# A graph attention layer: two 0/1 masks per adjacency tile replaced by one weight of two packed float16 parts

**Trace summary.** The page is one execution under the profiler, slowest core; times in us unless marked ns, Lnnn a source line. Parts: engine busy times, 40 slices in busy tenths (PEclk is TensorE's granted clock), DMA queues, the critical chain, the costliest instruction groups (busy, mean ns, idle before and its releaser), DMA issues.

```text
span 268.5 us, 7485 instructions
## 1 busy us (share of the span) xinstructions
PE 255.5 (95%) x3176; PEld 235.4 (88%) x3176; DVE 245.2 (91%) x361; ACT 189.5 (71%) x246; POOL 20.2 (8%) x43
## 2 busy tenths in 40 slices
PE   2999899999999999999999999999999999999992
PEld 2677788999998899999999999999999999999992
DVE  5998999999999999999999999998897999996176
ACT  2779999999968956767737987655529986555231
POOL 1187200000000106000000000000000000000000
PEclk9999999999999999999999999999999999999999
DMA  6999787998889979899998797999995879950002
GB/s 213 402 416 413 269 254 291 355 378 316 291 296 338 314 260 332 248 323 387 384 352 304 269 323 258 319 388 375 305 298 181 272 259 319 320 170 0 2 7 73
DMA packets 24193, 75.67 MB, mean 282 GB/s; under 512 B 1632, under 2 KB 5984, under 8 KB 24032
## 3 DMA queue, kind: packets, MB, share of 16 engines
q1 hardware_dynamic: 24016, 75.06, 79.3%
q10 hardware_dynamic: 144, 0.13, 0.2%
HBM read 73.08 MB, written 2.11 MB: 280 GB/s over the span
## 4 chain that ended last, share of the span: by engine, by line
issue 67%; DVE 12%; PE 10%; ACT 6%; POOL 2%; DMA 1%; POOLq 0%; ACTq 0%; DVEq 0%
DVE v L472 7%; PE ps L813 3%; PE ps L810 3%; ACT fin L359 3%; PE ps L788 2%; ACT cd L373 1%; DMA wp<-in_w_pack 1%; PE ps L798 1%; DVE UV L605 1%; DVE stats L562 1%; POOL tt L772 1%; ACT UV L365 1%; PE ps L851 1%; DVE cd L482 1%; ACT L373 0%
## 5 line engine op out<-in xcount | busy, mean ns | idle before, releaser
L810 PE MATMUL ps<-UV,cd 128*128 128x258 f16 x1024 | 235.1, 272 | 2.9 <-ACT cd L373 2.4
L813 PE MATMUL ps<-UV,cd 128*128 128x129 f16 x2048 | 235.1, 222 | 0.0
L813 PEld LDWEIGHTS ps<-UV,cd 128*128 128x128 f16 x2048 | 199.7, 98 | 13.4
L373 ACT ACTIVATE cd<-v,tie_col 128x2048 f16<-128x2048 bf16 x62 | 123.8, 2021 | 45.4 <-PE ps L813 27.5
L472 DVE SCALAR_TENSOR_TENSOR v<-adj_sb,pcol,q_row 128x1024 bf16<-128x1024 int32 x124 | 153.7, 1277 | 0.0
L810 PEld LDWEIGHTS ps<-UV,cd 128*128 128x128 f16 x1024 | 100.7, 98 | 4.2 <-ACT cd L373 3.3
L482 DVE TENSOR_SCALAR cd<-v 128x2048 f16<-128x2048 int16 x64 | 44.0, 687 | 7.5 <-PE ps L813 6.9
L359 ACT ACTIVATE fin<-H,ewr 128x129 f32<-128x129 f32 x64 | 20.2, 390 | 0.2 <-DVE ewr L594 0.2
L393 ACT ACTIVATE fin<-ps,ab 128x258 f32<-128x258 f32 x24 | 12.4, 518 | 10.5 <-PE ps L813 10.5
L779 POOL PARTITION_ALL_REDUCE bad<-bad x1 | 0.4, 382 | 159.7 <-DVE bad L545 159.7
L798 PEld LDWEIGHTS ps<-wp,hT 128*128 128x128 f32 x64 | 8.3, 193 | 4.0 <-ACT hT L312 2.3
(11 more groups left out here) (100 smaller groups left out, 86.1 us busy)
## 6 DMA issues: line engine op xcount, KB each, us to landing
adj_sb<-in_adj_t SPq DMA_DIRECT2D x64, 1024.0 KB, 5.9
xT<-in_x_t SPq DMA_DIRECT2D x8, 256.0 KB, 6.7
out<-xT SPq DMA_DIRECT2D x7, 256.0 KB, 6.3
x_sb<-in_x_p SPq DMA_DIRECT2D x3, 512.0 KB, 7.0
q_row<-q_dram SPq DMA_DIRECT2D x1, 1536.0 KB, 9.9
x_sb<-in_x_p SPq DMA_DIRECT2D x2, 256.0 KB, 4.0
wp<-in_w_pack ACTq DMA_DIRECT2D x1, 131.0 KB, 3.8
out<-xT SPq DMA_DIRECT2D x1, 128.0 KB, 1.8
```

The lines of the kernel that those rows point to most:

```text
L373: nc.scalar.activation(cd[:, 0, m % SLOTS, :], v[:, m % SLOTS, :], ACT.Sigmoid, bias=tie_col[:, 0:1], scale=STEEP).then_inc(c_ready, 1)
L810: nc.tensor.matmul(ps[:, k, 0:2 * NF], c, UV[:, jt, 0, :], start=(jt == 0), stop=False, skip_group_check=True)
L813: last = nc.tensor.matmul(ps[:, k, 2 * NF:3 * NF], d, UV[:, jt, 1, part * NF:(part + 1) * NF], start=False, stop=(jt == NT - 1), skip_grou ...
```

**Timings so far.**

- time, median of 3: 269.94 us
- the profiled execution: time, span: 270.03 us, 268.5 us
- TensorE matmul busy: 255.5 us, 95% of the span
- TensorE weight load busy: 235.4 us, 88%
- VectorE busy: 245.2 us, 91%
- ScalarE busy: 189.5 us, 71%
- moved by DMA: 75.67 MB, mean 282 GB/s
- granted TensorE clock: 1.0 over the span

**Task.**

```python
def _L0_gnn_ref(node_features, adjacency_matrix, W, b_W, a_vec, b_a):
    h = node_features @ W.T + b_W                       # 4096 x 128
    a1, a2 = (a_vec[:D_OUT], a_vec[D_OUT:])
    e = (h @ a1)[:, None] + (h @ a2)[None, :] + b_a[0]
    e = jnp.where(e > 0, e, 0.2 * e)
    scores = jnp.where(adjacency_matrix > 0, e, jnp.float32(NEG_INF))
    attention = jax.nn.softmax(scores, axis=1)          # 4096 x 4096
    return attention @ h

h = jnp.maximum(_layernorm(x, axis=-1), 0.0)
x = x + _L0_gnn_ref(h, adj, W, b_W, a_vec, b_a)
```

**Patch.** The attention weight of a pair, in units of a row factor, is now max(g, e) with g from the output's row and e from the neighbour, both float32 words that hold two float16 numbers (an upper part and the rest). ScalarE turns an adjacency tile into 0 or a very large bf16 number (ReLU with a scale of 2^120), and VectorE takes max(g, e) and then the minimum with that. The word is read by TensorE as two float16 stationary matrices, every second element of the slot. U is gone; V's high part is multiplied by both parts of the weight and V's low part by the upper one, and all three products go into the same 129 columns of PSUM. The adjacency buffer is released by ScalarE's mask; there are 8 mask slots and 4 weight slots. The row factors on the sums are gone, and b_W is added to x by GpSimd in the prologue instead of by VectorE during the groups. The weight pairs of the first 8 tiles and then of all are packed in the prologue.

```diff
-                            c, d = cd[:, 0, m % SLOTS, col:col + P], cd[:, 1, m % SLOTS, col:col + P]
-                            nc.tensor.matmul(ps[:, k, 0:2 * NF], c, UV[:, jt, 0, :], start=(jt == 0),
-                                             stop=False, skip_group_check=True)
-                            for part in range(2):
-                                last = nc.tensor.matmul(ps[:, k, 2 * NF:3 * NF], d, UV[:, jt, 1, part * NF:(part + 1) * NF],
-                                                        start=False, stop=(jt == NT - 1), skip_group_check=True)
+                            nc.tensor.matmul(ps[:, k, 0:NF], w16[:, m % SLOTS, col:col + P, 1], V[:, jt, 0:NF],
+                                             start=(jt == 0), stop=False, skip_group_check=True)
+                            nc.tensor.matmul(ps[:, k, 0:NF], w16[:, m % SLOTS, col:col + P, 1], V[:, jt, NF:2 * NF],
+                                             start=False, stop=False, skip_group_check=True)
+                            last = nc.tensor.matmul(ps[:, k, 0:NF], w16[:, m % SLOTS, col:col + P, 0], V[:, jt, 0:NF],
+                                                    start=False, stop=(jt == NT - 1), skip_group_check=True)
...
-                def c_part(m):
-                    act.wait_ge(v_ready, 2 * m + 2)
-                    if m >= SLOTS:
-                        act.wait_ge(mm_done, m - SLOTS + 1)
-                    nc.scalar.activation(cd[:, 0, m % SLOTS, :], v[:, m % SLOTS, :], ACT.Sigmoid,
-                                         bias=tie_col[:, 0:1], scale=STEEP).then_inc(c_ready, 1)
+                def mask_part(m):
+                    act.wait_ge(adj_loaded[m % HELD], 16 * (m // HELD + 1))
+                    if m >= MASKS:
+                        act.wait_ge(w_ready, 2 * (m - MASKS) + 2)
+                    nc.scalar.activation(mask[:, m % MASKS, :], adj_sb[:, m % HELD, :], ACT.Relu,
+                                         scale=CONNECTED).then_inc(mask_ready, 1)
...
-                    nc.vector.scalar_tensor_tensor(v[:, m % SLOTS, side * GC:(side + 1) * GC],
-                                                   adj_sb[:, m % HELD, side * GC:(side + 1) * GC],
-                                                   pcol[:, 2 * at + side:2 * at + side + 1],
-                                                   q_ps if m < FROM_PS else q_row[:, group * GC:(group + 1) * GC],
-                                                   ALU.min, ALU.subtract).then_inc(v_ready, 1)
-                def d_part(m):
...
-                    nc.vector.tensor_scalar(cd[:, 1, m % SLOTS, :], v[:, m % SLOTS, :].bitcast(I16),
-                                            float(NOT_CONNECTED), None, ALU.is_lt).then_inc(d_ready, 1)
+                        dve.wait_ge(mask_ready, m + 1)
+                        if m >= SLOTS:
+                            dve.wait_ge(mm_done, m - SLOTS + 1)
+                    nc.vector.scalar_tensor_tensor(w[:, m % SLOTS, side * GC:(side + 1) * GC],
+                                                   g_ps if m < FROM_PS else g_row[:, group * GC:(group + 1) * GC],
+                                                   pairs[:, 1, 2 * at + side:2 * at + side + 1],
+                                                   mask[:, m % MASKS, side * GC:(side + 1) * GC],
+                                                   ALU.max, ALU.min).then_inc(w_ready, 1)
...
                 for c in range(NCH):
                     take_chunk(c)
                     if c == 2:
+                        mask_part(0)
                         weights(0)
-                        products(0, 0)
                     if c == 3:
-                        products(0, 1)
+                        products(0)
                     if c + 2 < NCH:
                         relu_chunk(c + 2)
                     if c == 3:
                         highs(0)
+                    if c == 4:
+                        mask_part(1)
                     if c == 6:
-                        products(1, 0)
-                spread_rows()
-                products(1, 1)
+                        mask_part(2)
+                products(1)
                 highs(1)
                 weights(1)
...
+                mask_part(3)
+                spread_rows()
+                mask_part(4)
+                products(2)
+                highs(2)
+                for m in range(5, NM):
...
+                    mask_part(m)
+                    if m % 2 == 1 and (m + 1) // 2 < NCH:
+                        products((m + 1) // 2)
+                        highs((m + 1) // 2)
+                    if group >= 1 and at in TAKE_AT:
+                        take_sums(group - 1, TAKE_AT.index(at))
...
-                    for k in range(4 * half, 4 * half + 4):
-                        g = GI * group + k
-                        nc.scalar.activation(fin[:, k, :], ps[:, k, 0:2 * NF], ACT.Copy, scale=ab[:, 0, g:g + 1])
-                        nc.scalar.activation(fd[:, k, :], ps[:, k, 2 * NF:3 * NF], ACT.Copy,
-                                             scale=ab[:, 1, g:g + 1]).then_inc(evacuated, 1)
+                    k = slice(4 * half, 4 * half + 4)
+                    nc.scalar.activation(fin[:, k, :], ps[:, k, 0:NF], ACT.Copy).then_inc(taken, 1)
```

More of the change, by code:

```diff
@@ L11 @@
 I32 = mybir.dt.int32
-I16 = mybir.dt.int16
 BF16 = mybir.dt.bfloat16
@@ L23 @@
 SPREAD_MAX = 8.0
[L27 to L33, removed]
+SLOPE_OUT = 1.0 - SLOPE
+CEILING = 40000.0
+FLOOR = 1.0
+UPPER = 0xFFFFE000 - (1 << 32)
+CONNECTED = 2.0 ** 120
 _SETS = ((0, 4), (4, 8), (8, 16), (16, 24), (24, 32))
@@ L60, in gat_layer_kernel @@
     SLOTS = 4
-    EARLY = 2
+    MASKS = 8
     FROM_PS = 2
     STEPS = 7
-    ADD_AT = (4, 7)
-    SCALE_AT = (5, 8)
-    ROWS_AT = (7, 10)
+    TAKE_AT = (1, 2)
+    INVERT_AT = (5, 7)
+    SCALE_AT = (9, 11)
+    ROWS_AT = (9, 11)
+    REST_AT = HELD + MASKS + 2
     SETS = _SETS
@@ L86, in gat_layer_kernel @@
         adj_sb = sb("adj_sb", [P, HELD, 2 * GC], I32)
[L87 to L91, removed]
+        mask = sb("mask", [P, MASKS, 2 * GC], BF16)
+        w = sb("w", [P, SLOTS, 2 * GC], F32)
+        g_row = sb("g_row", [P, N], F32)
+        V = sb("V", [P, NT, 2 * NF], F16)
         H = sb("H", [P, NT, HC], F32)
@@ L109, in gat_layer_kernel @@
         cc = sb("cc", [P, 2], F32)
[L110 to L113, removed]
+        norm = sb("norm", [P, 1], F32)
+        root = sb("root", [P, 1], F32)
         gg = sb("gg", [P, 2], F32)
         st = sb("st", [P, NT, 2], F32)
[L116 to L121, removed]
+        eg = sb("eg", [P, 2, NT], F32)
+        bounded = sb("bounded", [P, 2, NT], F32)
+        upper = sb("upper", [P, 2, NT], F32)
+        pairs = sb("pairs", [P, 2, NT], F32)
+        ev = sb("ev", [P, NT], F32)
+        evr = sb("evr", [P, NT], F32)
         tt = sb("tt", [P, 10], F32)
@@ L174, in gat_layer_kernel @@
         scores_ready = sem("scores_ready")
-        p_ready = sem("p_ready")
-        q_ready = sem("q_ready")
+        exps_ready = sem("exps_ready")
+        bounded_ready = sem("bounded_ready")
+        upper_ready = sem("upper_ready")
+        pairs_ready = sem("pairs_ready")
         rows_spread = sem("rows_spread")
[L178 to L181, removed]
+        g_row_ready = sem("g_row_ready")
+        gT_ready = sem("gT_ready")
+        g_kept = sem("g_kept")
+        g_rest_loaded = sem("g_rest_loaded")
         t_limits = sem("t_limits")
@@ L286, in _ @@
                     load_adj(m)
-                    if m == HELD + 2:
-                        sp.wait_ge(qT_ready, 1)
+                    if m == REST_AT:
+                        sp.wait_ge(gT_ready, 1)
                         for b in range(4):
[L291 to L299, removed]
+                            sp.dma_start(g_dram.rearrange("(g b p) -> b g p", b=4, p=32)[b, :, :],
+                                         gT[32 * b:32 * b + 32, :]).then_inc(g_kept, 16)
+                    if m == REST_AT + 3:
+                        sp.wait_ge(g_kept, 4 * 16)
+                        sp.dma_start(g_row[:, GC:N], g_dram[GC:N].rearrange("(a n) -> a n", a=1).to_broadcast([P, N - GC])
+                                     ).then_inc(g_rest_loaded, 16)
                     if group >= 1 and at == PAIRS - 2:
@@ L342, in weights, with products @@
                         act.wait_ge(shift_ready, 1)
-                    nc.scalar.activation(ew[:, 0, r], st[:, r, T], ACT.Exp, bias=tt[:, 4:5])
-                    nc.scalar.activation(ew[:, 1, r], st[:, r, T], ACT.Exp, bias=tt[:, 5:6],
+                    nc.scalar.activation(eg[:, 0, r], st[:, r, S], ACT.Exp, bias=tt[:, 6:7], scale=-SLOPE_OUT)
+                    nc.scalar.activation(eg[:, 1, r], st[:, r, T], ACT.Exp, bias=tt[:, 4:5],
+                                         scale=SLOPE_OUT).then_inc(exps_ready, 1)
+                    nc.scalar.activation(ev[:, r], st[:, r, T], ACT.Exp, bias=tt[:, 5:6],
```

(161 more changed lines are left out.)

146 lines of the change are left out of this document (49 added, 97 removed).

**After the run.** Change in run time: -18.0%.

| | before | changed |
|---|---|---|
| time, median of 4 | 269.93 us | 221.43 us (220.54 to 221.82) |
| ratio, 95% interval | 1 | 0.820 [0.8187, 0.8212] |
| span of the profiled execution | 268.5 us | 219.0 us |
| first product of the stream | 24.7 us | 31.9 us |
| products: number, columns a block | 3072, 516 | 3072, 387 |

The kernel is faster by 48.5 us.

What follows compares the result with a forecast made beforehand. The prediction took TensorE to bound the stream, DMA close behind, with ScalarE setting group 0. Group 0's end at 77, 48 steps of 2.85 (137) and a 4.5 tail gave 218.5 us of span, about 220 us, range 211 to 238.

Steps and rivals of the forecast that it cites:

- TensorE bounds the kernel before: TensorE's stream: three products of 129 columns a block, about 0.058 us each, 178 us for 1024 blocks; before, matmuls busy 235.1 us.
- The stream runs at 2.85 us a step: Stream of 16-block steps: bound by TensorE at 2.85 us a step, DMA close behind at 2.5 to 2.8 us a transfer.
- The prologue puts the first product at 28 us: Prologue: ScalarE's three added masks, 6 us, against about 3 of products that go, move the first product from near 25 to 28.
- Group 0 is set by ScalarE and ends at 77 us: Group 0: ScalarE's mask pass of 2.02 us plus about 0.95 for products and splits needs nearly 3.0 a step; end at 77.
- The sum: Whole span: 77 to the end of group 0, 137 for 48 steps of 2.85, tail 4.5; 218.5 us, about 220 as time.
- The rival: TensorE's weight loads, stride two, one after another: 3072 at 98 ns take 301 us, kernel about 334; chance of slower 0.06.

**Why the time came out as it did, and where the forecast stood.**

The main cause of the gain is the number of columns that TensorE streams for each block of 128 x 128, 387 instead of 516. With a fourth product of 129 columns put back into the changed kernel and nothing else altered, it took 277.9 us (one run); without it 221.4. So a product of 129 columns a block is worth 56.5 us (1024 blocks x 57.5 ns are 58.9), and everything else in the change together costs 8 us against the kernel before, 269.6 us in those runs. The profiles divide these 8 us: the first product of the stream comes at 31.4 us instead of 24.7, the stream of 516 columns takes 241.1 us instead of 238.7, and the tail is 1.3 us shorter. The longer stream fits a cost of each product beside its columns, four of 129 columns in place of one of 258 and two of 129: when two products of the changed kernel were joined into one of 258, a block took 6 ns less.

The forecast was 220 us, in a range of 211 to 238, and 221.4 was measured. Point by point:

- *TensorE bounds the kernel before; a product of 129 columns takes about 58 ns, so the stream needs 178 us.* Right: 57.5 to 57.7 ns, and 179 us busy. The forecast took this from the pairs of such products in the old trace. With 117 columns a product took 53.2 ns, so it's the columns.
- *The stream runs at 2.85 us a step, with DMA at TensorE's heels.* TensorE does hold the changed kernel: with half the bytes of adjacency it still took 220.6 us, DMA at 0.62 and TensorE never idle from 80 to 200 us. The step was over-sized by 0.07 us: the 48 steps behind group 0 took 133.5 us, 2.78 each, where the forecast had 137. The supply (transfer, mask, weight) is as close as forecast: without the third product the kernel still took 220.4 us, TensorE idling 45 us while the DMA engines stayed at a share of 1.02 and 401 GB/s. Of that time 2.7 us are the clock: the last 80 products took 7.3 us, mostly at 0.50, where 57.5 ns each make 4.6. By this estimate the supply alone would hold the kernel near 217.7 us, about 3 us below what TensorE alone holds it at.
- *The prologue puts the first product at 28 us.* This is the term that was mis-sized most: 31.9 us, a delay of 7 us instead of 3. I had added up ScalarE's extra work and left out what it waits for. The first mask stands ahead of the first exponentials on ScalarE and waited 2.8 us for the first transfer (it starts at 18.8 us), so the packing of the pairs came at 21.1 us; TensorE had nothing to do from 18 to 22 us, its granted clock then fell to 0.52, and the 16 products that spread the packed weights over the partitions took 3.65 us where 16 of the same shape had taken 1.95 in the kernel before. With only that mask moved behind the exponentials the first product came at 26.6 us and the kernel took 218.1 us.
- *Group 0 is set by ScalarE and ends at 77 us.* It ended at 81.7 us, and TensorE set it: it waited in three places only, 3.3 us in all, the last of them before 46 us. The rest is the late start, 16 steps of 2.77 us and a clock of 0.50 at 40 to 42 us, behind the longest of the waits. ScalarE set something else there, the pace of the supply: from 50 to 70 us it was busy for 19.9 of the 20 us, and the DMA engines moved 352 to 358 GB/s, against about 400 later.
- *The sum.* It was 77 + 137 + 4.5 = 218.5 us of span; measured were 81.7 + 133.5 + 3.8 = 219.0. Group 0 was put 4.7 us too low and the steps behind it 3.5 us too high, so that the total came within 1 us is luck in part.
- *The rival: loads of 98 ns with a stride of two, one after another, 334 us.* It fell. Loads still show 97 to 100 ns and start every 57.5 ns, so they overlap; read densely they took 98 to 101 ns and the kernel 221.8 us; with one load in three left out a block still took 0.17 us. The Trainium skill ("TensorE: Matmul & The Clock Gate", section "Weight-path perf modes — Fast Weight Load (FWL) and DoubleRow") states that the fast load of 128 non-float32 weights takes packed or strided reads; the equal times of the dense and the strided kernel agree.

What the supply's end is made of is shown only in part. Between group ends the masks follow the transfers every 2.5 us, which is 1.049 MB at about 415 GB/s. From the 17th mask at 72.3 us to the last at 203.8 the mean is 2.80 us a step, and without the third product, where TensorE had slack, it was the same. The very last transfer is issued behind stores in the same queue that hold the queue for 5.5 us, waiting for VectorE's rows; with half the bytes the last mask still came at 201.8 us. How much of the supply's end is bandwidth and how much this order wasn't tried. What the kernel without the third product would take at full clock is an estimate and wasn't measured.

**What to carry to other kernels.**

Cutting TensorE's columns was worth its columns at 2.4 GHz plus about 4 ns a product here, until the next resource is full; work out that resource's own end before counting on more. For that, follow its slowest stretch too: 64 MB of adjacency at 400 GB/s behind a start at 20 us would end at 188 us, but ScalarE held the transfers back in group 0, and the last mask came at 203.8. When a trace shows two resources full at once, relieve each alone; if neither helps, look for a change that moves both (here an earlier first mask, 3.3 us), and look at the clock of the relieved one, for its new gaps can hide what was gained. In a prologue, look at an in-order engine's first wait for data, for what stands behind it waits as well; here TensorE also came back from that gap at half its clock.

**What the runs showed of the hardware that was not expected.**

- Granted clock: after 3.8 us without work (18.2 to 22.0 us) the granted clock was 0.52 in the 2 us that followed, the 1.2 GHz level for nearly all of them, and 0.63 in the next; after the wait of 2.3 us at 36.6 to 38.8 us it was 0.50 at 40 to 42 us. The kernel with two products ended at 0.50 from 204 to 214 us. Less work for TensorE bought gaps, and the gaps a lower clock.
- Weight loads of 97 to 101 ns start every 57.5 ns, for some 2000 in a row, dense or with a stride of two.
- A product costs a bit more than its columns: 129 at 2.4 GHz are 53.75 ns and 57.5 were measured, 117 are 48.75 and 53.2 were measured. Two of 129 joined into one of 258 saved 6 ns a block.
